# A paged-attention layer kernel: values rebuilt through DRAM pieces with a scatter, attention masks on ScalarE, norms spread by products

### What is the reference?

```python
# x: 32 batches x 32 tokens x 256; 8 query heads, 4 key heads of 32; blocks of 16 positions; window 128
q, k, v = x @ Wq.T, x @ Wk.T, x @ Wv.T                   # per head
q, k = rope(rms(q, q_scale), pos), rope(rms(k, k_scale), pos)   # pos = kv_lens[b] + t
blk, off = take_along_axis(block_tables, pos // 16), pos % 16
k_blocks = k_blocks.at[blk, :, off, :].set(k)            # later writers win where blocks are shared
v_blocks = v_blocks.at[blk, :, off, :].set(v)
k_all, v_all = k_blocks[block_tables], v_blocks[block_tables]
allowed = (kpos <= pos) & (kpos > pos - 128)
p = softmax(where(allowed, q @ k_all.T * SCALE, -inf))
x = x + (p @ v_all) @ Wo.T
x = x + einsum('bct,bcd->bdt', x, weights[subjects]) + bias[subjects]
```

### What was edited?

- Rows are ordered batch by batch (8 window blocks of one batch side by side, 3 entries of one batch side by side) instead of block by block; the table is spread over the partitions by broadcasting loads.
- Window values are stored to a DRAM buffer (window_v), the rows that a merged entry replaces are patched in the gathered copy and scattered into that buffer, and v2 and v2t are loaded from DRAM in their final layout, in chunks of 8 batches, the tails twice. No values are turned on TensorE, and v2t has another form.
- The merged values are stored and patched ahead of the keys, in two halves; window values are gathered ahead of window keys.
- The masks are two Relu activations on ScalarE (a distance, not 0 or 1), eight pairs ahead of the loop and the others in it; VectorE and GpSimd make none. The factors of the rope gains move from GpSimd to ScalarE.
- All copies out of PSUM of turned rows are ScalarE's. The rotation and the norms of the keys go by halves; the second half of the queries is rotated and turned inside the first passes of the loop.
- The query norms are spread over the partitions by products with slices of the identity, in place of four VectorE operations and a product.
- PSUM banks are dealt anew, and TensorE runs 18 products on zeros at the start and 8 ahead of the turns of the window keys.
- The selected weights of the second layer are made by GpSimd inside the loop.

The core of the diff:

```diff
-        "slot": np.stack([4 * k + quad - BACK for k in range(NROW)], 1),
-        "ent_off": BLOCK * quad[:, None] + np.arange(BLOCK),
+        "slot": np.stack([p % BACK - BACK, p % BACK - BACK, p % NWR], 1),
+        "batch": np.stack([p // BACK, HALF + p // BACK, p // NWR, b], 1),
+        "ent_off": BLOCK * (p % NWR)[:, None] + np.arange(BLOCK),
...
+        turns = [("k", 2, q) for q in range(4)] + [("k", 0, q) for q in range(4)] + [("q", 0, 0), ("q", 1, 0)]
+        turns += [("k", 1, q) for q in range(4)] + [("q", 0, 1), ("q", 1, 1)]
+        bank_of = [2, 4, 7, 3, 0, 1, 2, 4, 5, 6, 7, 4, 5, 6, 4, 5]
+        norm_bank = 7
         def before(u):
...
-                return copy(v2[:, 4 * q:4 * q + 4, :].rearrange("p b d -> p (b d)"), bank)
             if kind == "q":
-                return copy(qT[:, 16 * q:16 * q + 16, tile, :], bank.rearrange("p (b t) -> p b t", t=T))
-            nj = NWR if tile == 2 else 4
-            src = bank[:, 0:4 * nj * B].rearrange("p (o j b) -> p o j b", o=4, j=nj)
-            dst = kT[:, :, 64 * tile:64 * tile + nj * BLOCK] if kind == "k" else vTt[:, 0:B, 0:TAIL] if tile == 2 else vT[:, :, 64 * tile:64 * tile + 64]
-            if kind == "v":
-                return copy(dst.rearrange("p b (j o) -> p b j o", o=BLOCK)[:, :, :, 4 * q:4 * q + 4], src.rearrange("p o j b -> p b j o"))
-            return copy(dst.rearrange("p b (j o) -> p o j b", o=BLOCK)[:, 4 * q:4 * q + 4], src)
...
+            for tile in range(2):
+                sp.wait_ge(got_vg[tile], 16)
+                sp.dma_start(window_v[P * tile:P * tile + P, :], vg[:, tile, :]).then_inc(window_stored[tile], 16)
+            for scratch, rows, merged, stored in ((scratch_v, vg, merged_v, stored_v), (scratch_k, kg, merged_k, stored_k)):
+                for h in range(2):
+                    sp.wait_ge(merged, 2 * h + 2)
+                    cols = slice(ROW // 2 * h, ROW // 2 * h + ROW // 2)
+                    sp.dma_start(scratch[:, cols], rows[0:NENT, 2, cols]).then_inc(stored, 16)
+            tails = scratch_v.rearrange("(b j) n -> b (j n)", j=NWR).rearrange("b (p d) -> p b d", d=P)
+            window = window_v.rearrange("(b j) n -> b (j n)", j=BACK).rearrange("b (p d) -> p b d", d=P)
+            def load_tails(k):
+                b = slice(CHUNK * k, CHUNK * k + CHUNK)
+                for row in (0, 64):
+                    sp.dma_start(v2t[row:row + TAIL, b, :], tails[:, b]).then_inc(got_tails[k], 16)
+            def load_values(k):
+                b = slice(CHUNK * k, CHUNK * k + CHUNK)
+                sp.dma_start(v2[:, b, :], window[:, b]).then_inc(got_v2[k], 16)
+            sp.wait_ge(stored_v, 32)
+            load_tails(0)
+            sp.wait_ge(scattered_v[0], 16)
+            load_values(0)
+            load_tails(1)
+            load_values(1)
+            sp.wait_ge(scattered_v[1], 16)
+            for k in range(2, B // CHUNK):
+                load_values(k)
+                load_tails(k)
             chunks = [(0, 2), (2, 4), (4, 6), (6, 7), (7, 8)]
             for lo_, hi_ in chunks:
                 sp.wait_ge(fin_ready, hi_)
@@ -340,53 +346,39 @@
...
-            for tile in (2, 0, 1):
+            for dst, src, tile, got in ((kg, kc, 2, got_kg), (vg, vc, 2, got_vg), (vg, vc, 0, got_vg), (vg, vc, 1, got_vg), (kg, kc, 0, got_kg), (kg, kc, 1, got_kg)):
                 n = NENT if tile == 2 else P
-                for dst, src, got in ((kg, kc, got_kg), (vg, vc, got_vg)):
-                    nc.gpsimd.indirect_dma_start(
-                        out=dst[0:n, tile, :], out_offset=None, in_=src,
-                        in_offset=bass.IndirectOffsetOnAxis(ap=ids_i[0:n, tile:tile + 1], axis=0)).then_inc(got[tile], 16)
...
-            for n in range(NPAIR):
-                nc.gpsimd.tensor_scalar(mask[:, n, P:NPOS], C[:, COLS["rpos"][0] + P:COLS["rpos"][1]], upper[:, n:n + 1], None,
-                                        ALU.is_gt).then_inc(tail_mask_ready, 1)
...
+            pool.wait_ge(stored_v, 32)
             for tile in range(2):
-                patch_gathered(tile, vg, scratch_v, (stored_v, 16), got_vg, patched_v)
+                pool.wait_ge(window_stored[tile], 16)
+                patch_gathered(tile, vg, scratch_v, patched_v)
+            pool.wait_ge(stored_k, 32)
             for tile in range(2):
-                patch_gathered(tile, kg, scratch_k, (stored_k, 32), got_kg, patched_k)
-            pool.wait_ge(qss_ready, 2)
+                pool.wait_ge(got_kg[tile], 16)
+                patch_gathered(tile, kg, scratch_k, patched_k)
+            for tile in range(2):
+                pool.wait_ge(patched_v[tile], 16)
+                nc.gpsimd.indirect_dma_start(
+                    out=window_v, out_offset=bass.IndirectOffsetOnAxis(ap=home[:, tile:tile + 1], axis=0),
+                    in_=vg[:, tile, :], in_offset=None,
+                    bounds_check=2 * P - 1, oob_is_err=False).then_inc(scattered_v[tile], 16)
+            pool.wait_ge(qss_ready, 1)
+            pool.wait_ge(q_done, 4)
             nc.gpsimd.memset(prob[:, :, :, NPOS:SECOND], 0.0).then_inc(zeroed, 1)
-            pick_weights()
...
@@ -431,8 +434,12 @@
                 for j in range(2):
                     pr = prob[:, n % 3, j, 0:2 * SECOND].rearrange("p (g n) -> p g n", g=2)[:, :, 0:NPOS]
                     nc.gpsimd.tensor_tensor(pr, pr, rden[:, n, 2 * j:2 * j + 2].unsqueeze(2).broadcast_to([P, 2, NPOS]), ALU.mult).then_inc(normed, 1)
-                if n < BT:
-                    spread_weights(n)
+                if n < NSUB // 2:
+                    pick_weights(range(2 * n, 2 * n + 2))
+                elif n == NSUB // 2:
+                    pool.wait_ge(q_roped, 2)
+                    for r in range(BT):
+                        spread_weights(r)
...
+            for k in range(4):
+                ins = v.scalar_tensor_tensor(hit[:, B * k:B * k + B], iota[:, 0:B], C[:, COLS["batch"][0] + k:COLS["batch"][0] + k + 1], ints[:, 0, :],
+                                             ALU.is_equal, ALU.mult, accum_out=kv_p[:, k:k + 1])
+            link(ins)
             link(v.tensor_copy(kv_pi[:, :], kv_p[:, :]))
             v.tensor_scalar(c_i[:, :], kv_pi[:, :], BLOCK - 1, None, ALU.bitwise_and)
...
+            def rope_tables(s):
+                for h in range(2):
+                    a = slice(16 * h, 16 * h + 16)
+                    v.tensor_tensor(ropeA[:, s, :, a], trig[:, 1, s, :, :], gained[:, s, a].unsqueeze(1).broadcast_to([P, NTILE, 16]), ALU.mult)
+                    ins = v.tensor_tensor(ropeB[:, s, :, a], trig[:, 0, s, :, :], gsin[:, s, a].unsqueeze(1).broadcast_to([P, NTILE, 16]), ALU.mult)
+                ins.then_inc(rope_ready, 1)
+            dve.wait_ge(gains_ready, 1)
+            dve.wait_ge(trig_ready, 1)
+            rope_tables(1)
             dve.wait_ge(counts_done, 1)
             v.tensor_scalar(keep[:, :], PB[0:NENT, 3, 160:160 + BLOCK], -1.0, 1.0, ALU.mult, ALU.add).then_inc(keep_ready, 1)
             link(v.tensor_tensor(wpart[:, :, :], PB[:, 3, 192:224].rearrange("p (w n) -> p w n", w=2),
@@ -532,24 +554,13 @@
...
+            for h, n in enumerate(halves):
+                dve.wait_ge(kv_copied, 2 * h + 2)
+                k4 = kv[:, n, 0:P].rearrange("p n (g d) -> p n g d", g=G)
+                ka4, ks4 = ka[:, n].rearrange("p n (g d) -> p n g d", g=G), ksw[:, n].rearrange("p n (g d) -> p n g d", g=G)
+                swapped(ks4, k4, ropeB[:, 1, n], [P, NTILE // 2, G, 16])
+                link(straight(ka4, k4, ropeA[:, 1, n], [P, NTILE // 2, G, HD]))
+                dve.wait_ge(ksq_ready, h + 1)
+                v.reduce_sum(ssk[:, n, :], ksq[:, 512 * h:512 * h + 512].rearrange("p (n g d) -> p n g d", n=NTILE // 2, g=G), AX.X).then_inc(kss_ready, 1)
+                link(v.tensor_tensor(ka[:, n], ka[:, n], ksw[:, n], ALU.add))
+                dve.wait_ge(krms_ready, h + 1)
+                link(v.reciprocal(rk[:, n, :], rk[:, n, :]))
+                for k in range(2):
+                    m = slice(2 * k, 2 * k + 2)
+                    v.tensor_tensor(k4[:, m], ka4[:, m], rk[:, 4 * h + 2 * k:4 * h + 2 * k + 2, :].unsqueeze(3).broadcast_to([P, 2, G, HD]),
+                                    ALU.mult).then_inc(k_roped, 1)
...
-                merge(vg, k, comp_v_done, merged_v)
-            rope_tables(0)
+                merge(vg, k, comp_v_banks, comp_v_done, merged_v)
             dve.wait_ge(got_kg[2], 16)
             for k in range(4):
-                merge(kg, k, comp_k_done, merged_k)
-            halves = [slice(0, NTILE // 2), slice(NTILE // 2, NTILE)]
+                merge(kg, k, comp_k_banks, comp_k_done, merged_k)
...
+            def rotate_q(half):
+                n = halves[half]
+                q4 = qs[:, n, :].rearrange("p n (h d) -> p n h d", h=H)
+                link(swapped(qsw[:, n, :].rearrange("p n (h d) -> p n h d", h=H), q4, ropeB[:, 0, n], [P, NTILE // 2, H, 16]))
```

(224 more changed lines are left out.)

252 lines of the change are left out of this document (94 added, 158 removed).

### What did one profiled run look like?

The page is one execution under the profiler, slowest core; times in us unless marked ns, Lnnn a source line. Parts: engine busy times, 40 slices in busy tenths (PEclk is TensorE's granted clock), DMA queues, the critical chain, the costliest instruction groups (busy, mean ns, idle before and its releaser), DMA issues.

```text
span 123.1 us, 3474 instructions
## 1 busy us (share of the span) xinstructions
PE 99.7 (81%) x1286; PEld 79.3 (64%) x1286; DVE 100.2 (81%) x347; ACT 73.5 (60%) x221; POOL 70.6 (57%) x107
## 2 busy tenths in 40 slices
PE   0029999999656599999763798999999999998861
PEld 0029988888545599999652566667676767675540
DVE  0599352799999999979969899999999999978421
ACT  1305736774456499917957667676767676767110
POOL 8347888899910588888401667644444444444400
PEclk9999999999999769999999779999999999999999
DMA  3979999998008744000000000000020002001111
GB/s 80 299 248 295 227 240 242 423 415 327 16 0 264 216 117 112 32 0 0 5 0 0 0 8 0 5 0 5 0 91 3 3 5 85 5 0 48 43 43 43
DMA packets 5744, 12.14 MB, mean 99 GB/s; under 512 B 1710, under 2 KB 4142, under 8 KB 4846
## 3 DMA queue, kind: packets, MB, share of 16 engines
q0 software_dynamic: 1376, 6.44, 16.7%
q1 hardware_dynamic: 3968, 4.95, 13.1%
q10 hardware_dynamic: 384, 0.53, 1.4%
HBM read 12.82 MB, written 2.62 MB: 125 GB/s over the span
## 4 chain that ended last, share of the span: by engine, by line
PE 43%; DVE 26%; ACT 8%; issue 8%; POOL 7%; DMA 5%; SPq 1%; POOLq 0%; ACTq 0%
POOL xboth L433 7%; PE PB L984 6%; PE PB L895 6%; DMA xn<-in_x 5%; PE PB L813 4%; DVE kg L652 4%; PE PB L949 3%; PE PB L919 3%; PE PB L953 3%; DVE kg L552 3%; DVE vg L552 3%; ACT kT L297 3%; PE PB L903 3%; PE PB L807 3%; PE PB L939 3%
## 5 line engine op out<-in xcount | busy, mean ns | idle before, releaser
L433 POOL TENSOR_TENSOR xboth<-xboth,rden 128x352 f32<-128x352 f32 x32 | 24.1, 775 | 28.5 <-DVE rden L658 28.5
L769 ACT ACTIVATE xboth<-kg,low 128x176 f32<-128x176 f32 x64 | 27.5, 431 | 14.9 <-DVE low L652 14.9
L652 DVE CUSTOM_DVE_ANT_0 kg<-PB,mask,rqS 128x176 f32<-128x176 f32 x64 | 21.4, 391 | 1.4 <-issue 1.2
L665 DVE COPY xboth<-PB 128x512 f32<-128x512 f32 x16 | 11.0, 690 | 3.3 <-PE PB L953 3.3
L949 PE MATMUL PB<-C,xboth 128*128 128x128 f32 x32 | 10.2, 320 | 3.5 <-POOL xboth L433 2.8
L637 DVE TENSOR_SCALAR mask<-C,lower 128x128 f32<-128x128 f32 x32 | 12.4, 430 | 0.0
L953 PE MATMUL PB<-C,xboth 128*128 128x128 f32 x64 | 12.2, 281 | 0.0
L769 ACT ACTIVATION_READ_ACCUMULATOR xboth<-kg,low 128x1 f32 x64 | 12.0, 187 | 0.0
L939 PE MATMUL PB<-kT,qT 32*64 32x176 f32 (+2 forms) x384 | 10.0, 290 | 1.2 <-ACT kT L297 1.2
L807 PE MATMUL PB<-qsw,xn 128*128 128x128 f32 x16 | 3.6, 423 | 8.6 <-DMA xn<-in_x 8.6
L382 POOL TENSOR_SCALAR mask<-C,upper 128x48 f32<-128x48 f32 x16 | 10.3, 670 | 0.1
(11 more groups left out here) (180 smaller groups left out, 250.8 us busy)
## 6 DMA issues: line engine op xcount, KB each, us to landing
xn<-in_x SPq DMA_DIRECT2D x2, 512.0 KB, 6.9
scratch_v<-vg SPq DMA_DIRECT2D x1, 768.0 KB, 4.3
scratch_k<-kg SPq DMA_DIRECT2D x2, 384.0 KB, 3.1
out<-xn SPq DMA_DIRECT2D x3, 256.0 KB, 2.2
wT<-in_w_qkvT SPq DMA_DIRECT2D x1, 512.0 KB, 8.0
C<-in_shape_const ACTq DMA_DIRECT2D x1, 440.0 KB, 5.4
woT<-in_w_oT SPq DMA_DIRECT2D x1, 256.0 KB, 9.0
out<-xn SPq DMA_DIRECT2D x2, 128.0 KB, 1.7
```

The source lines that it names most:

```text
L433: nc.gpsimd.tensor_tensor(pr, pr, rden[:, n, 2 * j:2 * j + 2].unsqueeze(2).broadcast_to([P, 2, NPOS]), ALU.mult).then_inc(normed, 1)
L652: v.tensor_tensor_reduce(masked[:, n % 3, g, :], PB[:, g, 0:NPOS], mask[:, n, P * (g % 2):P * (g % 2) + NPOS], rqS[:, n, g:g + 1], 3e38, A ...
L665: v.tensor_copy(pT[:, n % 2, 0:512], PB[:, 4, :]).then_inc(p_main_ready, 1)
L769: a.activation(prob[:, n % 3, g // 2, SECOND * (g % 2):SECOND * (g % 2) + NPOS], masked[:, n % 3, g, :], ACT.Exp, scale=-1.0, bias=low[:, ...
```

### What were the times without the change?

| | us |
|---|---|
| median of 3 runs | 124.85 (124.37 to 124.92) |
| the profiled execution's own time | 124.92 |
| its span | 123.1 |
| busy: PE, DVE, ACT, POOL | 99.7, 100.2, 73.5, 70.6 |
| chain that ended last: PE, DVE, ACT, issue, POOL, DMA | 43%, 26%, 8%, 8%, 7%, 5% |

### Faster or slower?

The changed kernel takes 132.46 us (median of 4 runs, 131.76 to 135.18) against 124.88 for the kernel before in the same comparison. The forecast was 115.7 us with a range of 110.5 to 122, and faster.

A forecast was written before the change was run, and what follows sets the result against it. The prediction took preparation, the first two attention passes and the steady passes, finally paced by TensorE, to carry the time: 124.85 - 3.6 - 3.1 - 2.4 = 115.7 us, range 110.5 to 122.

The forecast's parts named there:

- The preparation: Up to the first row minimum: value turns leave TensorE, key patch ends last; minimum near 60 instead of 63.59, 3.6 us saved.
- ScalarE's copies of turned keys: End of the preparation: ScalarE copies eight turns alone, about 1 us each, with about 2.5 us of table work among them.
- The first passes: Attention loop, minimum of pass 0 to that of pass 1: 7.1 us falls to about 4, 3.1 us saved.
- The steady passes: Later attention passes: VectorE's masks go, TensorE at some 2.8 us a pass sets the pace; 0.2 in each of 12, 2.4 saved.
- The masks on ScalarE: Steady passes: VectorE's two masks, about 0.61 us a pass, return on ScalarE, which has room.
- The other side that was named: Value path through DRAM reaches first weighting near 78, not 70 us, stalls loop 10 us, giving about 126; slower 0.08.

### Why was the prediction wrong?

**The main cause: GpSimd's selection of the second layer's weights, moved into the loop.** This is the step of the prediction that failed: its sum had no term for the selection, although the change puts it there. Selecting 8 subjects is 15 operations of 0.6 to 0.7 us. The kernel before made them between 48.6 and 60 us, when GpSimd had nothing else to do. In the changed kernel GpSimd stands idle in that very stretch, 12.9 us before its first normalization, and then makes them between the normalizations of passes 0 to 3. A pass needs about 3.05 us; there GpSimd went 4.49 us from one normalization to the next. TensorE takes its instructions in order, and the product of the second layer for the first four batches needs all the weights: it waited 5.7 us, until 84.0, with scores and turns of later passes behind it. From 80 to 90 us TensorE was granted 1.2 GHz, where the kernel before had 2.4. Its projection of four products took 1.84 us there, against 1.06 later. The passes 0 to 5 took 31.21 us instead of 19.47.

With the selection put back ahead of the loop the changed kernel's ratio to the kernel before fell from 1.043 to 0.985 (123.45 us), and passes 0 to 5 took 21.89 us. With the selection alone moved into the loop the kernel before took 135.30 us, ratio 1.082, with the same 4.5 us steps and a stall of 6.0 us. Both ways show the cause: everything else in the change taken together is a gain of 1.5% (0.7 to 2.2). That is still far from the 9 us that were forecast, and 123.45 lies above the forecast's upper end of 122, so other terms failed too; they follow.

The granted clock was 0.84 from 75 to 80 us, 0.50 from 80 to 85, in which the wait ends, still 0.50 from 85 to 90 with TensorE busy all the time, and 0.97 from 90 to 95. The Trainium skill (TensorE: Matmul & The Clock Gate, "What's actually happening") says that the throttled state is the default and that "activity releases the throttle". The trace agrees: the clock fell around the wait and rose again behind work without a gap.

**The preparation.** Predicted: first minimum near 60 in place of 63.6, by taking the value turns off TensorE, with a wait for the patched keys ending last. The mechanism was right and the size too small: it came at 57.63. Up to the turns of the window keys the forecast was close: they started at 47.94, and the forecast was 49.6 less 2 for an earlier merge. Two errors cancelled in it. The key merge ended 3.4 us earlier, not 2, but its store and patch took 10.2 us in place of 8.4: the merged keys had landed by 41.65, and GpSimd issued their patch at 43.77, behind the two patches of the values. The term that was too large is ScalarE's copies of turned keys, taken at 1 us each. With rows batch by batch a copy of 128x512 took 580 ns against 1045:

Groups of ScalarE by form, the kernel before first, then the changed one: line, operation, names, shapes, count, busy us, mean ns.

```profile
L297 ACT COPY kT<-PB 128x512 f32<-128x512 f32 x4 | 4.2, 1045 | 3.2 <-PE PB L895 3.2
```

```profile
L282 ACT COPY kT<-PB 128x512 f32<-128x512 f32 x7 | 4.0, 580 | 7.4 <-PE PB L925 7.4
```

The old copy wrote the batch index innermost, each element 176 away from the last; the new one writes four neighbouring elements (16 bytes) at a time. The Trainium skill (SBUF — State Buffer, "Door 1: The DMA port swizzle") states that SBUF has lines of 16 bytes and that each access that crosses to a new line pays a penalty. The two rows agree with it for the destination, though the order of reading changed as well, and no run separates the two.

**The first passes.** Predicted: 7.1 us from the minimum of pass 0 to that of pass 1, and 3.1 to be saved. That was a misreading. The chain of waits shows minima at 63.59 and 70.73, but not the one between, which VectorE's timeline of the kernel before has:

```profile
67.09 0.40 DVE L652 CUSTOM_DVE_ANT_0 kg<-PB,mask,rqS 128x176 f32<-128x176 f32 x1
```

So 7.14 us are two passes, with only about 1 us to gain over the steady pace. Nothing was gained. From the minimum of pass 0 to that of pass 2 it took 8.68 us in the changed kernel, and 9.22 with the selection put back ahead of the loop. The chain of waits goes through the second query rotation there (2.5 us of VectorE's work) and through ScalarE's copies of two query turns (0.96). In the two further runs, which also moved VectorE's reciprocal or ScalarE's mask, the two passes took 10.5 us; TensorE was granted 0.51 of its clock from 60 to 65 us in one and 0.57 from 65 to 70 in the other, where the changed kernel had 1.00, and what brought that about stays open. So the first passes give back 1.5 to 3.4 us of what the preparation gains.

**The steady passes.** Predicted: 0.2 us less in each of 12, because VectorE loses its masks and TensorE needs 2.8 us a pass. VectorE did lose them, and the pace stayed: 6.11 us for two passes against 6.14. TensorE needs more than 2.8. Ten microseconds of the steady loop in the kernel before, then in the changed one, busy times in the order PE, PEld, DVE, ACT, POOL:

```profile
90.00:100.00 10.00, 9.93 (x198) 6.90 (x197) 9.66 (x44) 7.30 (x33) 5.23 (x8) 1.00 0.05 14
```

```profile
100.00:110.00 10.00, 9.82 (x228) 6.55 (x217) 8.12 (x40) 7.66 (x34) 5.40 (x8) 1.00 0.09 29
```

TensorE was busy 9.93 of 10 us already, which at 3.07 us a pass is 3.05; the estimate of 2.8 was the failed term. VectorE had been full beside it (9.66) and fell to 8.12, and relieving one of two was worth nothing. A run confirms it: with the selection ahead of the loop and VectorE's reciprocal also moved ahead of its copy of the turned probabilities, VectorE idled 0.6 us a pass and TensorE worked almost without a gap, at 3.03 us a pass.

**The masks on ScalarE.** Predicted to have room there. In busy time it has, but the mask stood between the exponentials and the output copy that TensorE's projection waits for. With the selection put back ahead of the loop, every second pass took 3.60 us while masks were made. With the mask moved behind the copy as well they took 3.12, 1.44 us less over passes 4 to 8. In the changed kernel as it is, one such pass of 3.60 (pass 8) is left behind the GpSimd stall; it and pass 6, which took 3.99 us behind the stall against 3.14, make up the 1.22 us that the late passes cost.

**The other side that was named.** The prediction gave the value path through DRAM as the strongest way to be slower, by a stall of 10 us at the first product with the values. That product came at 66.4 us, after a wait of 0.25 for VectorE's copy. DMA had 6.3 MB more to move and was done by about 66. So there was no such stall; what the value path did cost in the trace is the delay of about 2 us of the key patch, and no run takes it away to measure it. That a loss came at all, of about the size that was feared, had another cause.

### What carries over to other kernels?

List every operation that a change moves, with its engine and the stretch it lands in, side work too, and add it to the period of that engine in that stretch: 2.7 us of selecting in a loop whose period is 3.05 and in which GpSimd already works 1.5 could not be hidden, and the period became 4.49. An operation that feeds a product in an in-order queue must be ready before that product's turn, or everything behind it waits; here TensorE also came back at half its clock. In an attribution by chain, take periods from the timeline of one repeated operation, since the chain skips instances; and before counting a relief of one engine, see whether another is full beside it.

### What did the runs show of the hardware?

VectorE's rotation of the second half of the queries reads two tiles of SBUF. Alone it took 0.69 us an operation; in the three runs where GpSimd was selecting at the same moment, one of the two took 1.11 to 1.21. VectorE's timeline in the changed kernel with the selection put back ahead of the loop:

```profile
60.89 1.83 DVE L570 TENSOR_TENSOR qsw<-qs,wbd 128x512 f32<-128x512 f32 x2
62.76 1.23 DVE L574 TENSOR_TENSOR qs<-qs,wbd 128x1024 f32<-128x1024 f32 x1
```

The same pair in the changed kernel, with GpSimd idle then:

```profile
58.92 1.29 DVE L571 TENSOR_TENSOR qsw<-qs,wbd 128x512 f32<-128x512 f32 x2
```

So the selection ahead of the loop costs about 0.5 us of VectorE's path, and one of GpSimd's operations stretched from 0.73 to 1.05 us. The Trainium skill (SBUF — State Buffer, "SBUF: two separate sides") describes a port pair that the two engines share as an exclusive lock, for VectorE operations with two SBUF inputs against a GpSimd one that reads SBUF. The trace agrees in kind: both lengthened operations are such.
